# A perceiver kernel's state-space stage: a new order of work on all engines, its first transposes in the pass before, its out-projection by channel halves

## The diff under test

The last cross-attention pass now holds the first round's transposes (one half behind each copy of its output) and the residual of round 0; the setup of m_out and A stands before that pass. Within a round, dt's matmuls are put between those of chunks 4 and 5, all six xbc chunks come before the decay matmuls, and the order of taps and series on VectorE follows. The copies by D go from the end of a round's ScalarE program to behind the next round's uT. In round 1, round 0's gate stands before X, its projection and squares stand between xbc2 and xbc3, and its mean square and output come after all taps. Round 1's projection uses four banks, takes the first two channel chunks of all tiles behind the first half of the gate, then the third, then the squares and the fourth. The lists that fix the order of the semaphores follow and are left out here.

```diff
 
+        def out_bank(r, i):
+            return bank[i][:, 0:D] if r else bank[4 + i // 2][:, (i % 2) * D:(i % 2 + 1) * D]
+
...
             with act.Fori(0, NPAIR - 1) as p:
                 attn1_scalar(p, p + 1)
-            attn1_scalar(NPAIR - 1, None)
-
             act.wait_ge(weights4_in, 16 * 10)
             nc.scalar.activation(m_A, m_A, ACT.Exp).then_inc(set4a.done("expA"), 1)
             act.sem_inc(AI4.sem, AI4.round())
             act.sem_inc(AO4.sem, AO4.round())
+            attn1_scalar(NPAIR - 1, None)
+
 
             def scan_in_scalar(r):
                 act.wait_ge(*PI4.after("tr", r))
                 for k in range(2):
                     nc.scalar.activation(uT4[:, k, :], bank[k], ACT.Identity, bias=m_lnb[:, k:k + 1], scale=m_lnw[:, k:k + 1]).then_inc(AI4.done(f"uT{k}"), 1)
-                act.wait_ge(*VI4.after("dt_abs", r))
-                nc.scalar.activation(dts["e"], dts["a"], ACT.Exp, scale=-1.0).then_inc(AI4.done("dt_exp"), 1)
+                if r:
+                    skip(r - 1)
 
                 def conv_input(c):
...
                     squares(r - 1)
+                conv_input(3)
+                if r:
                     act.wait_ge(*PO4.after("y", r - 1))
                 for i in range(2):
                     act.wait_ge(*PI4.after(f"cd{i}", r))
                     nc.scalar.activation(dec[:, 2 * i:2 * i + 2, :, :], view(bank[3], "p (j h t) -> p j h t", j=2, t=S), ACT.Exp)\
                         .then_inc(AI4.done(f"decay{i}"), 1)
                 conv_silu("silu_bc", 4)
-                conv_input(2)
-                conv_input(3)
                 gate_silu(0)
                 gate_silu(1)
                 conv_silu("silu_x0", 0)
                 gate_silu(2)
                 gate_silu(3)
                 conv_silu("silu_x1", 2)
+
+            def skip(r):
                 if r:
                     act.wait_ge(*PO4.after("out1", r - 1))
                 for c in range(4):
                     act.wait_ge(*AI4.after(f"silu_x{c // 2}", r))
-                    nc.scalar.activation(y4[:, c, :], cv[r][:, c, :], ACT.Copy, scale=m_D[:, c:c + 1]).then_inc(AI4.done(f"xD{c}"), 1)
+                    nc.scalar.activation(y4[:, c, :], cv[r][:, c, :], ACT.Copy, scale=m_D[:, c:c + 1]).then_inc(AO4.done(f"xD{c}"), 1)
 
             def squares(r):
                 for i in range(2):
                     act.wait_ge(*VO4.after(f"yz{i}", r))
                     nc.scalar.activation(sq4[:, 2 * i:2 * i + 2, :], y4[:, 2 * i:2 * i + 2, :], ACT.Square).then_inc(AO4.done(f"square{i}"), 1)
 
-            act.wait_ge(*VE3.after("x1", NPAIR - 1))
             for r in range(NQUAD):
                 scan_in_scalar(r)
+            skip(NQUAD - 1)
             squares(NQUAD - 1)
 
             act.sem_inc(AC5.sem, AC5.round())
...
+            def scan_residual(r):
+                dve.wait_ge(*GO4.after("ratio1", r))
+                for i in range(4):
+                    dve.wait_ge(*VN4.after(f"norm{i}", r))
+                    nc.vector.scalar_tensor_tensor(x[:, 4 * r + i, :], xn4[:, i, :], ratio4[:, i:i + 1], x[:, 4 * r + i, :], ALU.mult,
+                                                   ALU.add).then_inc(VI4.done(f"xr{i}"), 1)
+
...
                     if s < NU:
                         dve.wait_ge(*PE3.after(f"sc{s}", p))
                         nc.vector.reduce_max(nmx3[:, s % 4:s % 4 + 1], bank[s % 2][:, 0:KEYS], AX, negate=True)\
...
                     nc.vector.tensor_tensor(t3[j], bank[4 + j][:, 0:D], c_bo, ALU.add).then_inc(VE3.done(f"bias{j}"), 1)
@@ -1308,29 +1332,28 @@
             dve.wait_ge(*XE.sem_value("x7"))
             with dve.Fori(0, NPAIR - 1) as p:
                 attn1_vector(p, p + 1)
-            attn1_vector(NPAIR - 1, None)
-
             dve.wait_ge(weights4_in, 16 * 10)
-            nc.vector.memset(xp[:, :, :, 0:TAPS - 1], 0.0).then_inc(set4.done("pad"), 1)
             for c in range(4):
                 nc.vector.tensor_scalar_mul(m_out[:, c, :], m_out[:, c, :], m_nw[:, c:c + 1]).then_inc(set4.done(f"nw{c}"), 1)
             dve.wait_ge(*set4a.sem_value("expA"))
             nc.vector.tensor_scalar_mul(m_A, m_A, -1.0).then_inc(set4.done("A"), 1)
             dve.wait_ge(*set4.sem_value("A"))
+            dve.sem_inc(VI4.sem, VI4.round())
+            dve.sem_inc(VO4.sem, VO4.round())
+            attn1_vector(NPAIR - 1, None)
...
                 if k:
                     dve.wait_ge(*VI4.after(f"tap{k - 1}_{c}", r))
                 else:
+                    dve.wait_ge(*set4.sem_value("pad"))
                     dve.wait_ge(*AI4.after(f"tap3_{c}", r))
...
-            def scan_in_vector(r, between):
+            def scan_in_vector(r):
+                for k in range(3):
+                    tap(r, k, 4)
                 step_widths(r)
-                for i, (k, c) in enumerate(((0, 4), (0, 5), (1, 4), (1, 5), (2, 4), (2, 5))):
+                if r == 0:
+                    scan_stats(1)
+                for i, (k, c) in enumerate(((0, 5), (1, 5), (2, 5), (0, 0), (1, 0), (2, 0), (0, 1))):
                     tap(r, k, c)
                     series(r, 13 - 2 * i)
-                tap(r, 0, 0)
-                series(r, 1)
-                tap(r, 0, 1)
+                tap(r, 1, 1)
                 dve.wait_ge(*VI4.after("dt_p1", r))
                 nc.vector.scalar_tensor_tensor(dt4[r], dts["p"], 2.0, dts["m"], ALU.mult, ALU.add).then_inc(VI4.done("dt"), 1)
-                tap(r, 1, 0)
+                tap(r, 2, 1)
                 dve.wait_ge(*VI4.after("dt", r))
                 nc.vector.tensor_tensor(dts["dtA"], dt4[r], m_A.unsqueeze(1).broadcast_to((P, 4, HM)), ALU.mult)\
                     .then_inc(VI4.done("dtA"), 1)
-                tap(r, 1, 1)
+                if r == 0:
+                    scan_norm(1)
+                else:
+                    scan_gate(0)
                 dve.wait_ge(*VI4.after("dtA", r))
                 if r:
                     dve.wait_ge(*PI4.after("cd1", r - 1))
                 nc.vector.tensor_tensor(view(xseg, "p j h t -> p (j h) t"),
                                         view(dts["dtA"], "p j h -> p (j h)").unsqueeze(2).broadcast_to((P, 4 * HM, S)),
                                         K["tri"].unsqueeze(1).broadcast_to((P, 4 * HM, S)), ALU.mult).then_inc(VI4.done("X"), 1)
-                tap(r, 2, 0)
-                tap(r, 2, 1)
-                between()
-                dve.wait_ge(*GO4.after("ratio1", r))
-                for i in range(4):
-                    dve.wait_ge(*VN4.after(f"norm{i}", r))
-                    nc.vector.scalar_tensor_tensor(x[:, 4 * r + i, :], xn4[:, i, :], ratio4[:, i:i + 1], x[:, 4 * r + i, :], ALU.mult,
-                                                   ALU.add).then_inc(VI4.done(f"xr{i}"), 1)
-                if r + 1 < NQUAD:
-                    scan_stats(r + 1)
                 for k in range(TAPS - 1):
                     tap(r, k, 2)
                     tap(r, k, 3)
-                if r + 1 < NQUAD:
-                    scan_norm(r + 1)
 
...
-            def first_round_gate():
-                scan_gate(0)
-                scan_mean_square(0)
-                scan_out(0)
-
-            scan_in_vector(0, lambda: None)
+            scan_in_vector(0)
             scan_states(0)
-            scan_in_vector(1, first_round_gate)
+            scan_residual(1)
+            scan_in_vector(1)
+            scan_mean_square(0)
+            scan_out(0)
             dve.wait_ge(*VO4.after("x1", 0))
             norm_ffn(0)
             scan_states(1)
...
+            def scan_transpose(r, k):
+                for i in range(4):
+                    pe.wait_ge(*VN4.after(f"norm{i}", r))
+                    last = nc.tensor.transpose(bank[k][:, i * P:(i + 1) * P], xn4[:, i, k * P:(k + 1) * P], ident)
+                if k:
+                    last.then_inc(PI4.done("tr"), 1)
+
             def attn1_tensor(p, nxt):
                 pe.wait_ge(*AT3.after("xnT", p))
                 for n in range(2):
@@ -1803,7 +1824,11 @@
                 pe.wait_ge(*AC3.after("o_evac0", p))
                 if nxt is not None:
                     transpose_norm(VN3, PT3, bank[0], xn3, "tr", "ln", nxt)
+                else:
+                    scan_transpose(0, 0)
                 pe.wait_ge(*AC3.after("o_evac1", p))
+                if nxt is None:
+                    scan_transpose(0, 1)
                 for j in range(2):
                     for c in range(4):
                         last = mm(bank[4 + j][:, 0:D], o3T[:, c, j * P:(j + 1) * P], c_wo[:, c, :], c == 0, c == 3)
...
-            def scan_transposes(r):
-                for i in range(4):
-                    pe.wait_ge(*VN4.after(f"norm{i}", r))
-                    for k in range(2):
-                        last = nc.tensor.transpose(bank[k][:, i * P:(i + 1) * P], xn4[:, i, k * P:(k + 1) * P], ident)
-                last.then_inc(PI4.done("tr"), 1)
```

(169 more changed lines are left out.)

1 line of the change is left out of this document (removed).

## The computation

```python
zxbcdt = u @ in_proj_w.T                      # 256 -> z 512, xBC 768, dt 8
z, xBC, dt = jnp.split(zxbcdt, [D_INNER, D_INNER + CONV_DIM], axis=-1)
xBC = conv_general_dilated(xBC, conv_w)       # causal, 4 taps a channel
xBC = jax.nn.silu(xBC + conv_b)
x, Bm, Cm = jnp.split(xBC, [D_INNER, D_INNER + NGROUPS * D_STATE], axis=-1)
dt = jax.nn.softplus(dt + dt_bias)
A = -jnp.exp(A_log)
def step(h, inputs):
    dtk, xk, Bk, Ck = inputs
    decay = jnp.exp(dtk * A)
    h = h * decay[:, :, None, None] + dtk[:, :, None, None] * xk[..., None] * Bk[:, None, None, :]
    y = jnp.einsum('bhpn,bn->bhp', h, Ck)
    return (h, y)
_, ys = jax.lax.scan(step, h0, (dt_t, x_t, B_t, C_t))
y = jnp.moveaxis(ys, 0, 1) + Dp[None, None, :, None] * xh
y = y.reshape(b, l, D_INNER) * jax.nn.silu(z)
y = y * jax.lax.rsqrt(jnp.mean(y * y, axis=-1, keepdims=True) + EPS) * norm_w
return y @ out_proj_w.T
```

## Where the time went without the edit

| what | value |
|---|---|
| median of three runs | 754.94 us (752.77 to 759.37) |
| profiled execution, its own time | 757.09 us |
| its span in the trace | 755.3 us |
| TensorE matmul busy | 646.9 us, 86% of the span |
| VectorE, ScalarE, GpSimd busy | 335.4, 223.3, 53.1 us |
| chain of waits, shares | TensorE 74%, VectorE 8%, issue 8%, ScalarE 7% |
| one tap on VectorE (128 x 512) | 748 ns, 36 of them |
| granted TensorE clock, mean of the span | 0.923 of full speed |

### One profiled run, no edit

The page is one execution under the profiler, slowest core; times in us unless marked ns, Lnnn a source line. Parts: engine busy times, 40 slices in busy tenths (PEclk is TensorE's granted clock), DMA queues, the critical chain, the costliest instruction groups (busy, mean ns, idle before and its releaser), DMA issues.

```text
span 755.3 us, 11659 instructions
## 1 busy us (share of the span) xinstructions
PE 646.9 (86%) x3896; PEld 473.2 (63%) x3896; DVE 335.4 (44%) x912; ACT 223.3 (30%) x509; POOL 53.1 (7%) x72
## 2 busy tenths in 40 slices
PE   4687877899899999699999999999868739769998
PEld 2355444455799888468668658658543518467886
DVE  2357566353312112358258258348446461522221
ACT  1162533714011110234234233233134420611110
POOL 1001010003010102300000002001000000000000
PEclk9799989889899999899999999999988876959999
DMA  9916199901278980533303303300000000000000
GB/s 254 298 47 178 35 318 368 277 10 48 64 264 309 306 292 32 151 124 106 105 0 105 105 0 87 122 0 2 1 1 0 1 1 1 1 2 1 14 14 28
DMA packets 54015, 76.86 MB, mean 102 GB/s; under 512 B 5429, under 2 KB 42646, under 8 KB 53982
## 3 DMA queue, kind: packets, MB, share of 16 engines
q1 hardware_dynamic: 52446, 72.23, 30.9%
q0 software_dynamic: 1536, 4.20, 1.6%
HBM read 68.26 MB, written 8.16 MB: 101 GB/s over the span
## 4 chain that ended last, share of the span: by engine, by line
PE 74%; DVE 8%; issue 8%; ACT 7%; POOL 1%; DMA 1%; POOLq 0%; SPq 0%; DVEq 0%; ACTq 0%
PE ps L1475 66%; PE ps L1773 2%; PE ps L1790 2%; DVE big L1336 2%; PE ps L1488 2%; POOL big L634 1%; DVE big L444 1%; ACT L752 1%; DVE big L1424 1%; DVE big L1418 1%; ACT big L737 1%; ACT big L862 1%; DMA big<-in_consts 1%; PE ps L1675 1%; ACT L710 1%
## 5 line engine op out<-in xcount | busy, mean ns | idle before, releaser
L1475 PE MATMUL ps<-big 128*128 128x256 f32 (+14 forms) x3432 | 599.8, 356 | 62.3 <-ACT big L900 18.8
L1475 PEld LDWEIGHTS ps<-big 128*128 128x128 f32 (+6 forms) x3432 | 417.7, 180 | 210.5 <-issue 115.2
L828 ACT ACTIVATE big<-ps,big 128x257 f32<-128x257 f32 x64 | 30.4, 476 | 73.0 <-DVE big L1276 43.8
L1179 DVE TENSOR_TENSOR big<-big,ps 128x512 f32<-128x512 f32 x16 | 11.0, 689 | 69.1 <-ACT big L794 69.1
L1488 PE MATMUL ps<-big 128*128 128x128 f32 x80 | 16.4, 351 | 29.3 <-DVE big L444 21.4
L453 POOL TENSOR_TENSOR big<-big 128x2 f32<-128x2 f32 x20 | 14.3, 716 | 352.9 <-DVE big L437 349.3
L1271 DVE TENSOR_REDUCE big<-ps 128x1 f32<-128x257 f32 x64 | 27.1, 424 | 21.3 <-PE ps L1475 21.3
L1336 DVE SCALAR_TENSOR_TENSOR big<-big 128x512 f32<-128x512 f32 x36 | 26.1, 748 | 22.7 <-ACT big L862 22.7
L692 ACT COPY big<-ps 128x512 f32<-128x512 f32 x20 | 11.7, 585 | 81.2 <-PE ps L1488 81.2
L1488 PEld LDWEIGHTS ps<-big 128*128 128x128 f32 x80 | 11.4, 173 | 35.5 <-DVE big L444 17.3
L1253 DVE TENSOR_SCALAR big<-ps 64x256 f32<-64x256 f32 x32 | 13.3, 417 | 39.4 <-ACT big L821 39.4
(11 more groups left out here) (168 smaller groups left out, 435.9 us busy)
## 6 DMA issues: line engine op xcount, KB each, us to landing
big<-in_e_gu SPq DMA_DIRECT2D x16, 1024.0 KB, 7.5
big<-in_ctx_N SPq DMA_DIRECT2D x16, 768.0 KB
big<-in_ctx_T SPq DMA_DIRECT2D x16, 514.0 KB
big<-in_e_dn SPq DMA_DIRECT2D x16, 512.0 KB, 9.0
big<-in_ctx_T SPq DMA_DIRECT2D x16, 257.0 KB
big<-in_ctx_last SPq DMA_DIRECT2D x8, 384.0 KB
expert_in<-big SPq DMA_DIRECT2D x1, 2944.0 KB, 19.2
big<-expert_in SPq DMA_DIRECT2D x16, 128.0 KB, 6.4
```

The source lines that it names most:

```text
L828: nc.scalar.activation(pr3[s % 4], bank[s % 2][:, 0:KEYS], ACT.Exp, bias=nmx3[:, s % 4:s % 4 + 1], accum_out=sm3[:, s % 4:s % 4 + 1]).then ...
L1475: return nc.tensor.matmul(o, l, r, start=first, stop=last)
```

## Forecast, written ahead of the run

The prediction took the state-space stage to be bound by TensorE's waits for VectorE and ScalarE and the lowered clock after each. Gains at the start, both rounds and the end, minus 1, made 27 in all: 728 us, 714 to 742.

## On the chip

Faster: a run takes 3.9% less time than it did.

| | before | after |
|---|---|---|
| median | 754.29 us (752.77 to 759.37, 4 runs) | 726.17 us (725.57 to 728.27, 4 runs) |
| ratio after to before | | 0.9614, 95% interval 0.9577 to 0.9650 |
| profiled execution, span | 757.09 us, 755.3 us | 725.66 us, 723.9 us |
| TensorE matmul busy | 646.9 us | 632.6 us |
| granted TensorE clock, mean | 0.923 | 0.943 |

The kernel is 28.1 us faster. On a second chip the same kernel after took 730.63 us against 754.46 (ratio 0.9651, interval 0.9578 to 0.9724).

What follows compares the result with a forecast made beforehand.

Steps and rivals of the forecast that it cites:

- The start: From attention's out-projection to the first input matmul: transposes and ScalarE's copies move into the pass, gain 4.8 us.
- Round 0: State-space stage, first round: row transposes start near 579 as copies, uT and dt work move behind them; another 9 to 10.
- Round 1: Around the squares and projection: idle about 6, a block of 15; net gain 8 to 10 us, and 3 behind it.
- The end: Stage end: projection starts behind the gate's first half, inside idle 6.42 us; four updates of x trail; net gain 2.
- VectorE's added work in the pass: Last cross-attention pass: VectorE's added work there costs 1 us.
- The way to slower: Both rounds: gate before decay matrix and chunk 3 behind projection chain serially, TensorE clock 0.69 or below, 763 us; slower 0.03.

## Review

### Why the prediction was right

The forecast was 728 us (714 to 742), the time 726.17. The mechanism was right: waits left TensorE's path. That the sum came within 2 us is in part luck, because errors of up to 4 us in its terms cancel.

**Main cause.** The stage was bound by waits of TensorE for ScalarE and VectorE, and the long ones cost twice: their own length, and a half-rate clock for the work behind them (0.50 in the first 3.6 us or more behind waits of 5.3, 6.0 and 12.4 us in the kernel before). The change shortened TensorE's idle time in the stage from 40.6 to 24.6 us, and its busy time from 99.8 to 85.3 us; 13.4 of these 14.5 us fell on the same instructions, which ran at a higher clock (1.1 are transposes that left the stage). Two moves carry it. Chunks 2 and 3 of the input ahead of the decay: putting them back behind it cost 15 to 18 of the 28 us; in the stage it cost 14.7, of which 10.4 were idle and 4.3 busy time of TensorE. The first transposes in the pass before: alone in the old order they gave 10.9 us, 8.9 of them in the stage. The kernel before with only this head moved and the kernel after with only the two chunks put back, 745.71 and 743.19 us, differ by the rest of the change: in the stage 6.9 us, of which 5.1 lie at its end, and the feed-forward gives back 2.6.

The old kernel with useless matmuls in four of its waits, and its order kept, gained 14.6 us (10.2 to 19.1; its trace shows 9.0 in the stage). Useless matmuls can help only through the clock, so the clock alone was worth 9 to 15 us in the old order. These overlap with the two moves, whose gains contain their own clock, and they are not to be added to them. The Trainium skill, "TensorE: Matmul & The Clock Gate", section "Part 1: The HAM clock gate", describes half rate as the engine's default that activity lifts. The traces agree, with 0.50 to 0.53 in the stretches behind the long waits and 1.00 later, but for the falls within busy stretches told in the last section.

**The start, forecast at 4.8 us.** Right in mechanism, too small. The 5.3 us between the out-projection and the first input matmul went away, but the 32 input matmul instructions behind them also fell from 12.04 to 8.6 us, since they no longer started cold. Alone the move was worth 8.9 us in the stage. The forecast said that TensorE works at a lowered clock after each wait, but priced this term as a wait only.

**Round 0, forecast at another 9 to 10.** The transposes to rows started 14.2 us earlier in the stage (15.7 in a second execution), as the two terms together said (4.8 and 9 to 10): of these 8.6 belong to the start and 5.6 to the round. The forecast gave the round's part to the copies by D, the copies of uT and the dt matmuls, which left the path, and to the early chunks. The moves did pay: from round 0's first decay matmul to the rows it took 23.9 us with the head moved alone, as in the kernel before, and 18.0 with these moves in and chunks 2 and 3 put back late; the wait of 3.48 us for uT and the 2.8 us of dt matmuls behind it are gone there. But 4.4 of these 5.9 us were lost ahead of the decay matmul, which the forecast did not see: it starts 19.1 us into the stage, where the kernel with the head moved alone had it at 14.7. Two more taps (1.6 us), the next round's statistics (1.9) and its norm (1.3) now stand ahead of X on VectorE, which has hardly any idle time there; that they are the cause was not tried alone. The rows thus came only 1.5 us earlier (37.1 and 38.6), and the two chunks gave the 4.1 us that remain.

**Round 1, forecast at 8 to 10 and 3 more.** In the profiled execution the idle time ahead of the projection was 7.25 us (6 forecast) and the block 14.2 us with xbc3 in it (15 forecast); round 1's scan came 25.4 us earlier in the stage, against about 26 by the forecast's terms. The reason that the block was shorter is the clock: 0.50 for 11.5 us before, 0.53 for 3.7 us after. But a second execution of the same kernel had 7.84 us of idle time and a block of 18.3, and its scan came 22.5 us earlier; so the good agreement here belongs to one execution. The two chunks are the main cause in both: with them late, the time from round 0's rows to round 1's scan was 65.3 us, about the 66.1 of before; with them early it was 54.9 and 59.3.

**The end, forecast at net 2.** The stage's end became 4.7 us shorter, and the feed-forward 3.2 us longer because it started at a clock of 0.50; net 1.5 (in a second execution 6.0, 2.8 and 3.2). The forecast had the net about right by luck: what it set against the gain were the four trailing updates; the loss by the clock behind them it did not see. With the projection's halves undone the kernel took 726.82 us, so the times show no gain by them.

**VectorE's added work in the pass, forecast at 1.** The four cross-attention passes took 227.4 us before and 228.4 after, from ScalarE's first copy of the query-key products to the second bias.

**The way to slower.** The forecast feared the gate ahead of X and chunk 3 behind the projection as one serial chain at a low clock, and gave it 763 us without a sum. The chain exists (VectorE waits 13.83 us for chunk 3's copy in round 1), but it is shorter than with both chunks behind the projection, where VectorE waited 23.72 us.

### What to carry to other kernels

Price a wait of TensorE as its length and the slower start of what follows it; here the second part, 13.4 us, was nearly as large as the first, 16.0. When several inputs feed a stage, put first on every engine those with the longest chain still behind them, and let work whose result is needed late (here the decay) wait. Look also at what follows a shortened end: here about 3 of the 4.7 to 6.0 us won at the stage's end were lost because the next stage started at half the clock.

### What the hardware showed that was not expected

The granted clock fell while TensorE was busy. In the kernel after, round 1's projection ran without a break from 635.52 to 649.88 us; the clock was 1.00 from 640 to 645, and in the next 4.9 us, 4.88 of them busy, it fell to a mean of 0.57. There the squares (a weight load of 128 x 128 for one column each) are mixed with the last projection matmuls. In the old kernel with filled waits it was 1.00 through the fill and through a wait of 1.21 us behind it, then 0.76 and 0.50 in two stretches that were 3.45 of 3.50 and 4.00 of 4.00 us busy, from the squares into the first projection matmuls; what part the short wait had in this is not shown. The squares do not always do it: those of round 0 in the first profile of the kernel after ran at 1.00. The cause stays open.

The same program also got different clocks in two executions: from round 0's projection to the scores of round 1 the kernel after took 23.52 us in one profile and 27.66 in the other, with idle times of 7.25 and 7.84 us before it. The two variants of it that leave this block as it is, one without the halves at the end and one with fills at the end, took 27.59 and 28.07. Differences of up to 4 us in one block are not the order's doing.
